# Graph layer and expert layer on one core: ScalarE's ring copy moved from one group behind to two groups behind

## The chip, the cores and the metric

The kernel runs on one core of a Trainium2 chip. The core has five engines with a queue each, which run side by side and meet only at semaphores: TensorE (PE, with its weight loads shown apart as PEld), VectorE (DVE), ScalarE (ACT), GpSimd (POOL) and SyncE (SP). The metric is the device time of one execution in microseconds (us), lower is better.

## The reference

`x` has 3,125 nodes of 256 numbers. There are 53,125 edges, sorted by their target node; each has a source node, one of 16 relations and a weight.

```python
def reference(x, src, dst, edge_type_16, edge_weight1, L0_gnn_weight, ...):
    # graph layer, on the layer-normalised x
    transformed = jnp.einsum('ni,rio->rno', h, weight)
    msg = transformed[rel_type, src] * norm
    out = jax.ops.segment_sum(msg, dst, num_segments=h.shape[0])
    ...
    x = x + _L0_gnn_ref(_layernorm(x, axis=-1), L0_gnn_weight, edge_weight1, src, dst, edge_type_16)
    # mixture of 8 experts, the best 2 of them for the whole batch, then a layer norm
    x = x + _L0_ffn_ref(_layernorm(x, axis=-1)[None], ...)[0]
    return x
```

## The kernel before

The graph layer first sums the weighted source rows for every pair of target node and relation, and only then multiplies by the 16 relation matrices. Edges are taken 128 at a time, three such tiles make a **group**, and there are 139 groups (`NGR`; the last has two tiles). For a group, numbered g from 0:

- GpSimd fetches the source rows of each tile by one indirect DMA into `gath` (L439), 12 tiles deep: it may be four groups ahead of the low parts (`lo_ready`).
- ScalarE multiplies the rows by the edge weight and rounds them: the high part `hi` (L577, function `split_hi`). It waits for the tile's gather (`gathered`) and for the sum of group g-2 (`summed`), since `hi` and `lo` hold two groups.
- VectorE makes the one-hot table `sel` (L851, `choose`) and what the rounding lost, `lo` (L857, `split_lo`).
- TensorE sums both parts into PSUM (L1200, `sum_group`), 12 matmuls. Two pairs of banks take turns, so the sum of group g waits until group g-2 has been copied out (`evacuated`), and for `sel` and `lo` of g.
- VectorE adds to the first node's columns what the ring already has for it (L867, `carry`). `carry(g)` waits for the sum of g and for the copy of g-1.
- ScalarE copies the group's window of nodes from PSUM into `ring`, a ring of 384 nodes (L590, `evacuate`), once `carry(g)` is done. Where the window goes over the ring's end, a second copy goes ahead of it (L589). That is so for 31 groups (`CROSSES`): 12 to 15, 29 to 32, 46 to 49, 63 to 66, 80 to 83, 97 to 100, 114 to 117 and 131 to 133.

Behind the sum of most groups, TensorE does a piece of the second product (L1222, `transform`): tiles of 128 nodes, 32 **units** of two matmuls each, into another bank. A plan fixed in the program gives each group its number of units (`PLAN`, at most 6): none for groups 0 to 3, two for group 9, none for group 10, two for groups 16, 22, 39, 56 and so on, four for groups 33, 50, 67, 84, 101 and 118, and six for nearly all others. The last 44 units follow the last group. When a tile is done, VectorE adds it to `x` and starts its layer norm; ScalarE takes a square root for it (L594, `root`, from three groups after the tile is done) and keeps a transposed copy (L600, `keep`). Behind the groups come the choice of experts and the expert layer (L1160 to L1162), which the change leaves alone.

Every engine's order is the order in which its code is written; nothing else moves it. VectorE does for each g: `sel(g)`, `lo(g)` in three parts, `carry(g-1)`. ScalarE does for each g: `hi(g)` in three parts, `root` where one is due, the ring copy of g-1, `keep` where one is due.

Of the kernel before, what the change touches and what calls it, by code (L numbers as in the profile page):

```python
# [35 lines left out]
NGR = -(-N_TILES // GT)  # L36
# [75 lines left out]
def gnn_ffn(nc, x_in, src_in, dst_in, rel_in, norm_in, w_in, wr_in, br_in, w1_in, b1_in, w2_in, b2_in,  # L112
# [7 lines left out]
    with ctx:  # L120
# [194 lines left out]
        def sums(g):  # L315
            return ps[:, 2 * (g % 2):2 * (g % 2) + 2, :]
# [212 lines left out]
        def _(act):  # L529
# [42 lines left out]
            def split_hi(gr):  # L572
                if gr >= 2:
                    act.wait_ge(summed, gr - 1)
                for j in tiles_of(gr):
                    act.wait_ge(gathered[j % (4 * GT)], 16 * (j // (4 * GT)) + 16)
                    nc.scalar.activation(hi[:, j % (2 * GT), :], gath[:, j % (4 * GT), :], ACT.Copy,  # L577
                                         scale=norm_flat[:, j:j + 1]).then_inc(hi_ready, 1)

            def evacuate(gr):  # L580
                n = GN_LAST if gr == NGR - 1 else GN
                window = sums(gr)[:, :, 0:n * N_RELS].rearrange("p h (n r) -> p h r n", r=N_RELS)
                at0 = act.value_load(place0[0:1, gr:gr + 1], min_val=0, max_val=RN - 1)  # L583
                act.wait_ge(carried if gr else summed, max(gr, 1))
                if TILES_BEFORE[gr]:
                    act.wait_ge(transformed, TILES_BEFORE[gr])
                if CROSSES[gr]:
                    at1 = act.value_load(place1[0:1, gr:gr + 1], min_val=FRONT - GN, max_val=FRONT - 1)  # L588
                    nc.scalar.activation(agg_before[:, :, :, bass.ds(at1, n)], window, ACT.Copy).then_inc(crossed, 1)  # L589
                nc.scalar.activation(agg[:, :, :, bass.ds(at0, n)], window, ACT.Copy).then_inc(evacuated, 1)  # L590

            def root(t):
                act.wait_ge(mv2_ready, t + 1)
                nc.scalar.activation(root2[:, t % 2:t % 2 + 1], mv2[:, t % 2, 1:2], ACT.Sqrt, bias=eps[:, 0:1]  # L594
                                     ).then_inc(root_ready, 1)

            def keep(t):
                act.wait_ge(xl_tp, t + 1)
                for h in range(KH):
                    nc.scalar.activation(acc[:, h, t * P:(t + 1) * P], bank[6][:, h * P:(h + 1) * P], ACT.Copy,  # L600
                                         accum_out=mean_sum[:, h, t:t + 1]).then_inc(xlt_ready, 1)

            for gr in range(NGR):
                split_hi(gr)
                if gr == 0:
                    act.wait_ge(places_ready, 1)
                for t in range(NT):
                    if gr == DONE_AT[t] + 3:
                        root(t)
                if gr > 0:  # L610
                    evacuate(gr - 1)
                if gr == 3:
                    act.wait_ge(b1_tp, 1)
                    nc.scalar.activation(b1t[:], bank[6][:, 0:N_EXPERTS * NF], ACT.Copy).then_inc(b1t_ready, 1)
                for t in range(NT):
                    if gr == DONE_AT[t] + 6:
                        keep(t)
            evacuate(NGR - 1)
            for t in range(NT):
                if DONE_AT[t] + 3 >= NGR:  # L620
# [735 lines left out]
```

## Time and profile before

| | us |
|---|---|
| median of 3 runs | 777.78 |
| lowest and highest of them | 776.93, 778.11 |
| the profiled execution's own time | 780.53 |
| its span, from the first instruction to the last | 778.6 |
| TensorE busy in the span | 715.5 (92%) |
| VectorE busy | 509.9 (65%) |
| ScalarE busy | 437.3 (56%) |
| GpSimd busy | 481.8 (62%) |

The profiled execution took 2.75 us more than the median, and 1.9 us of its time lie outside its span. Within the span, the first gather starts at 29.6 us, the sum of group 0 at 36.7, the sum of group 138 at 581.4, and the expert layer's products at 614.9. TensorE is busy for nearly all of what lies between 59 and 604 us; where it is not, and who keeps it waiting, is read from the timeline, the waits and the chain of work that ended last, since shares of busy time do not tell it.

### The profile page before, as it was taken

The page shows a single profiled execution, that of the slowest core. Times are in us where ns is not written, and L with a number is a line of the kernel's source. Part 1 is how long each engine was busy: PE and PEld are TensorE (multiplying, and loading weights), DVE is VectorE, ACT ScalarE, POOL GpSimd, SP SyncE. Part 2 cuts the span into 40 slices and gives each one's busy share as a digit, 9 for nine tenths or more (in the row PEclk, how much of TensorE's full clock was granted, in tenths as well). Part 3 has the DMA queues.
Part 4 walks back from the last instruction along what each step waited for, and adds up shares of the span by engine and source line. Part 5 has one row for each costly group of instructions (what it writes and reads, how often), then busy time and mean ns, then how long its engine had stood idle before and what let it go on. Part 6 is the DMA issues. An engine that isn't in the chain of part 4 may idle for free.

```text
span 778.6 us, 14523 instructions
## 1 busy us (share of the span) xinstructions
PE 715.5 (92%) x4571; PEld 663.1 (85%) x4571; DVE 509.9 (65%) x1211; ACT 437.3 (56%) x916; POOL 481.8 (62%) x513
## 2 busy tenths in 40 slices
PE   1189989999999999999999999999999599999993
PEld 1079879999998998999999999989998499999993
DVE  5566668857766765776776676577651667766773
ACT  4455665566656656666665666566550664553450
POOL 5477777777776777777777777777710162453441
PEclk9999999999999999999999999999999799999997
DMA  8963333333333333333333333333315100000001
GB/s 259 304 187 105 103 103 102 101 106 106 102 102 96 104 103 100 103 104 105 97 102 106 99 102 102 102 100 105 104 29 214 56 2 25 27 13 27 27 13 34
DMA packets 38607, 75.57 MB, mean 97 GB/s; under 512 B 7966, under 2 KB 22766, under 8 KB 38538
## 3 DMA queue, kind: packets, MB, share of 16 engines
q0 software_dynamic: 19968, 54.55, 24.2%
q1 hardware_dynamic: 18058, 19.34, 7.7%
q10 hardware_dynamic: 512, 0.85, 0.4%
q8 instruction: 32, 0.52, 0.3%
q14 instruction: 37, 0.30, 0.1%
HBM read 68.30 MB, written 6.41 MB: 96 GB/s over the span
## 4 chain that ended last, share of the span: by engine, by line
PE 81%; DVE 4%; ACT 4%; issue 3%; DMA 3%; ACTq 2%; POOL 1%; DVEq 1%; SPq 0%; POOLq 0%
PE ps L1222 40%; PE ps L1200 22%; PE ps L1160 6%; PE ps L1161 6%; PE ps L1162 6%; DVE lo L857 2%; DMA x<-in_x_dram 1%; ACT hi L577 1%; ACT xn L555 1%; POOL gath L439 1%; ACTq L583 1%; DMA gath<-xn_d,idx_col 1%; ACT ring L590 1%; ACTq L588 1%; PE ps L1231 1%
## 5 line engine op out<-in xcount | busy, mean ns | idle before, releaser
L439 POOL DMA_INDIRECT gath<-xn_d,idx_col x416 | 404.1, 971 | 141.7 <-issue 119.1
L1222 PE MATMUL ps<-w,ring 128*128 128x256 f32 (+1 forms) x1600 | 369.4, 380 | 0.0
L1222 PEld LDWEIGHTS ps<-w,ring 128*128 128x128 f32 (+1 forms) x1600 | 295.9, 190 | 35.7
L857 DVE SCALAR_TENSOR_TENSOR lo<-gath,norm_col,hi 128x256 fp32r<-128x256 f32 x416 | 183.7, 479 | 124.4 <-ACT hi L577 124.4
L1200 PE MATMUL ps<-sel,hi 128*128 128x176 f32 (+2 forms) x832 | 190.9, 311 | 23.1 <-DVE lo L857 22.6
L590 ACT ACTIVATE ring<-ps 128x896 f32 (+1 forms) x139 | 129.9, 935 | 145.7 <-DVE ps L867 145.3
L577 ACT ACTIVATE hi<-gath,norm_col 128x256 fp32r<-128x256 f32 x416 | 180.4, 502 | 14.8 <-DMA gath<-xn_d,idx_col 14.8
L1200 PE MATMUL ps<-sel,lo 128*128 128x176 f32 (+2 forms) x832 | 168.3, 284 | 0.0
L1200 PEld LDWEIGHTS ps<-sel,hi 128*128 128x128 f32 x832 | 136.6, 195 | 35.0 <-issue 27.9
L851 DVE TENSOR_TENSOR sel<-iota,ps 128x816 fp32r<-128x816 f32 (+1 forms) x139 | 138.1, 993 | 0.7 <-issue 0.4
L1200 PEld LDWEIGHTS ps<-sel,lo 128*128 128x128 f32 x832 | 131.0, 195 | 0.0
L687 ACT ACTIVATE g<-ps,b1s 128x256 f32<-128x256 f32 x104 | 43.4, 468 | 63.8 <-PE ps L1162 59.6
L1083 DVE TENSOR_TENSOR g_lo<-g,g_hi 128x512 fp32r<-128x512 f32 x52 | 49.4, 972 | 25.7 <-ACT g_hi L693 25.7
L867 DVE TENSOR_TENSOR ps<-ps,ring 128x32 f32<-128x32 f32 x138 | 29.8, 216 | 53.6 <-PE ps L1200 31.2
L589 ACT ACTIVATE ring<-ps 128x896 f32 x31 | 28.7, 927 | 59.2 <-DVE ps L867 59.2
L1160 PE MATMUL ps<-xs_hi,w_lo 128*128 128x256 f32 x208 | 60.2, 289 | 0.5 <-issue 0.5
L1161 PE MATMUL ps<-xs_lo,w_hi 128*128 128x256 f32 x208 | 59.9, 288 | 0.0
L1162 PE MATMUL ps<-xs_hi,w_hi 128*128 128x256 f32 x208 | 59.9, 288 | 0.0
L1160 PE MATMUL ps<-w_hi,g_lo 128*128 128x256 f32 x200 | 56.6, 283 | 0.0
L1161 PE MATMUL ps<-w_lo,g_hi 128*128 128x256 f32 x200 | 56.6, 283 | 0.0
L1162 PE MATMUL ps<-w_hi,g_hi 128*128 128x256 f32 x200 | 56.6, 283 | 0.0
L472 POOL TENSOR_TENSOR var_eps<-mv,eps 128x2 f32<-128x2 f32 (+1 forms) x13 | 2.5, 196 | 81.3 <-DVE mv L1102 81.3
(152 smaller groups left out, 585.9 us busy)
## 6 DMA issues: line engine op xcount, KB each, us to landing
gath<-xn_d,idx_col POOLq DMA_INDIRECT x416, 2.8
w<-in_L_gnn_weight_dram SPq DMA_DIRECT2D x16, 256.0 KB, 6.0
w_all<-in_L_ffn_W_dram SPq DMA_DIRECT2D x8, 512.0 KB, 7.0
out_dram<-o SPq DMA_DIRECT2D x11, 256.0 KB, 2.1
x<-in_x_dram SPq DMA_DIRECT2D x2, 640.0 KB, 7.9
xn_d<-xn SPq DMA_DIRECT2D x2, 640.0 KB, 3.4
w_raw<-in_L_ffn_W_dram SPq DMA_DIRECT2D x2, 512.0 KB, 4.1
x<-in_x_dram SPq DMA_DIRECT2D x1, 768.0 KB, 8.1
```

What stands on the lines that cost most here:

```text
L439: nc.gpsimd.indirect_dma_start(out=gath[:, slot, :], out_offset=None, in_=xn_d, in_offset=bass.IndirectOffsetOnAxis(ap=idx_flat[:, j:j + 1 ...
L577: nc.scalar.activation(hi[:, j % (2 * GT), :], gath[:, j % (4 * GT), :], ACT.Copy, scale=norm_flat[:, j:j + 1]).then_inc(hi_ready, 1)
L590: nc.scalar.activation(agg[:, :, :, bass.ds(at0, n)], window, ACT.Copy).then_inc(evacuated, 1)
L687: last = nc.scalar.activation(g[:, u % 2, v, :], bank[u][:, v * TG:(v + 1) * TG], ACT.Gelu, bias=b1s[:, q:q + 1])
L851: V.tensor_tensor(sel[:, gr % 2, 0:n, :], iota[:].unsqueeze(1).to_broadcast([P, n, WK]), win_flat[:, GT * gr:GT * gr + n].unsqueeze(2).to_ ...
L857: V.scalar_tensor_tensor(out=lo[:, j % (2 * GT), :], in0=gath[:, j % (4 * GT), :], scalar=norm_flat[:, j:j + 1], in1=hi[:, j % (2 * GT), : ...
L1083: V.tensor_tensor(g_lo[:, b, 2 * u:2 * u + 2, :], g[:, u % 2, :, :], g_hi[:, b, 2 * u:2 * u + 2, :].bitcast(F32), ALU.subtract).then_inc(g ...
L1160: mm(out_ap, a_lo, b_hi, start=first, stop=False)
L1161: mm(out_ap, a_hi, b_lo, start=False, stop=False)
L1162: return mm(out_ap, a_hi, b_hi, start=False, stop=last)
L1200: done = mm(sums(gr)[:, h, cols], part[:, j % (2 * GT), h * P:(h + 1) * P], sel[:, gr % 2, i, 0:n], start=first and part is hi, stop=last ...
L1222: done = mm(bank[4 + t % 2][0:n, 0:D], agg[:, h, r, col:col + n], w[:, r, h, :], start=k == 0, stop=k == UNITS - 1)
```

## The change

In ScalarE's loop over the groups, the ring copy behind `hi(g)` is that of group g-2 and no longer that of g-1. The copy of group 137 then stands behind the loop, ahead of that of group 138. No instruction is added or taken away on any engine, and the waits of each stay what they were.

```diff
                 for t in range(NT):
                     if gr == DONE_AT[t] + 3:
                         root(t)
-                if gr > 0:
-                    evacuate(gr - 1)
+                if gr > 1:
+                    evacuate(gr - 2)
                 if gr == 3:
...
                     if gr == DONE_AT[t] + 6:
                         keep(t)
+            evacuate(NGR - 2)
             evacuate(NGR - 1)
```

ScalarE's queue at the start of the loop, before. `gathered6` to `gathered8` are the three tiles of group 2; L583, L590 are the ring copy, and "waits summed" marks that of group 0:

```order
L577 ACTIVATE hi_136<-gath_135,norm_col_89 128x256 [waits gathered5]
L583 TENSOR_LOAD place0_95
L583 ISA x2
L590 ISA [waits summed]
L590 ACTIVATE ring_113<-ps 128x32x28
L577 ACTIVATE hi_136<-gath_135,norm_col_89 128x256 [waits gathered6,summed]
L577 ACTIVATE hi_136<-gath_135,norm_col_89 128x256 [waits gathered7]
L577 ACTIVATE hi_136<-gath_135,norm_col_89 128x256 [waits gathered8]
```

The same place after the change:

```order
L577 ACTIVATE hi_136<-gath_135,norm_col_89 128x256 [waits gathered5]
L577 ACTIVATE hi_136<-gath_135,norm_col_89 128x256 [waits gathered6,summed]
L577 ACTIVATE hi_136<-gath_135,norm_col_89 128x256 [waits gathered7]
L577 ACTIVATE hi_136<-gath_135,norm_col_89 128x256 [waits gathered8]
L583 TENSOR_LOAD place0_95
L583 ISA x2
L590 ISA [waits summed]
L590 ACTIVATE ring_113<-ps 128x32x28
```

The three high parts of group 2, each with its wait for a gather, have moved ahead of the ring copy of group 0.

ScalarE's queue at the first window that crosses the ring's end, group 12, whose copy is the pair L589 and L590. Before, it stands behind the high parts of group 13 (`gathered3` to `gathered5`):

```order
L577 ACTIVATE hi_136<-gath_135,norm_col_89 128x256 [waits gathered5]
L583 TENSOR_LOAD place0_95
L583 ISA x2
L588 TENSOR_LOAD place1_96 [waits transformed,carried]
L588 ISA x2
L589 ISA
L589 ACTIVATE ring_113<-ps 128x32x28
L590 ISA
L590 ACTIVATE ring_113<-ps 128x32x28
L577 ACTIVATE hi_136<-gath_135,norm_col_89 128x256 [waits gathered6,summed]
```

After the change, the pair of group 12 stands behind the high parts of group 14 (`gathered6` to `gathered8`):

```order
L577 ACTIVATE hi_136<-gath_135,norm_col_89 128x256 [waits gathered8]
L583 TENSOR_LOAD place0_95
L583 ISA x2
L588 TENSOR_LOAD place1_96 [waits transformed,carried]
L588 ISA x2
L589 ISA
L589 ACTIVATE ring_113<-ps 128x32x28
L590 ISA
L590 ACTIVATE ring_113<-ps 128x32x28
L577 ACTIVATE hi_136<-gath_135,norm_col_89 128x256 [waits gathered9,summed]
```

The wait for `carried` now meets a carry that was due a group earlier; the orders of VectorE, TensorE and GpSimd are the same in both programs.

## Rows read from the trace of the kernel before

**Rows 1.** Waits, whole span: engine, line, waited for, us in total, times, longest.
```profile
PE ps L1200 <- DVE lo L857: 22.6, 12, 14.6
```

**Rows 2.** Timeline of PE, sums of groups 15 to 18: start, us, instruction, [idle before].
```profile
96.67 0.43 PE L1200 MATMUL ps<-sel,hi 128*128 128x176 f32 x2 [0.43 <-DVE lo L857]
...
101.87 0.43 PE L1200 MATMUL ps<-sel,hi 128*128 128x176 f32 x2 [0.98 <-DVE lo L857]
...
106.51 0.43 PE L1200 MATMUL ps<-sel,hi 128*128 128x176 f32 x2 [2.13 <-DVE lo L857]
...
112.07 0.54 PE L1200 MATMUL ps<-sel,hi 128*128 128x176 f32 x2
```

**Rows 3.** Chain that ended last, one lap of groups 13 to 14: start, us, what.
```profile
93.00 0.23 DVE ps L867
...
93.89 0.07 ACT ring L589
...
94.71 0.18 ACT ring L590
...
95.50 0.51 ACT hi L577
96.04 1.11 DVE lo L857 x3
...
97.65 0.23 DVE ps L867
```

**Rows 4.** The same chain, a full group and what follows the waits.
```profile
68.68 2.59 PE ps L1222 x12
71.27 1.39 PE ps L1200 x12
...
108.15 4.28 PE ps L1222 x12
```

**Rows 5.** Windows: stretch, its us, busy us of PE, PEld, DVE, ACT, POOL, granted clock, DMA share, GB/s.
```profile
108.00:112.00 4.00, 4.00 (x13) 3.24 (x12) 3.40 (x8) 2.80 (x6) 3.09 (x4) 0.57 0.38 113
```

**Rows 6.** Timeline of PE at groups 33 and 34, and at group 119.
```profile
170.93 0.44 PE L1200 MATMUL ps<-sel,hi 128*128 128x176 f32 x2
...
174.42 0.43 PE L1200 MATMUL ps<-sel,hi 128*128 128x176 f32 x2
...
506.81 0.43 PE L1200 MATMUL ps<-sel,hi 128*128 128x176 f32 x2 [0.52 <-DVE lo L857]
```

**Rows 7.** Timeline of ACT: the start, then the first square root.
```profile
42.97 0.92 ACT L590 ACTIVATE ring<-ps 128x896 f32 x1 [0.38 <-issue]
...
46.04 0.51 ACT L577 ACTIVATE hi<-gath,norm_col 128x256 fp32r<-128x256 f32 x1 [0.71 <-DMA gath<-xn_d,idx_col]
...
81.30 1.29 ACT L577 ACTIVATE hi<-gath,norm_col 128x256 fp32r<-128x256 f32 x3
82.61 1.28 ACT L594 ACT_TABLE_LOAD   x1
83.90 0.29 ACT L594 ACTIVATE root<-mv,eps 128x1 f32<-128x1 f32 x1
```

**Rows 8.** Timeline of PE: the sums of groups 2 and 12.
```profile
44.94 0.70 PE L1200 MATMUL ps<-sel,hi 128*128 128x176 f32 x2 [0.50 <-DVE lo L857]
...
83.02 0.54 PE L1200 MATMUL ps<-sel,hi 128*128 128x176 f32 x2
```

**Rows 9.** Timeline of POOL: the last gathers of groups 12 and 23.
```profile
78.18 0.95 POOL L439 DMA_INDIRECT gath<-xn_d,idx_col  x1 [0.30 <-issue]
...
120.22 1.14 POOL L439 DMA_INDIRECT gath<-xn_d,idx_col  x1 [0.30 <-issue]
```

**Rows 10.** Line L439, whole span: count, ns min/median/max, first and last start; then us to landing.
```profile
L439 POOL DMA_INDIRECT gath<-xn_d,idx_col x416: 940/947/1204, 29.6 to 566.7; - x139
...
DMA to landing us min/median/max: 2.6/2.8/6.5
```

**Rows 11.** The same for the gathers issued from 120 to 124 us.
```profile
DMA to landing us min/median/max: 2.9/3.3/3.8
```

## The prediction

> **What bounds the kernel now.** I read four views in this order. The table of busy time says that TensorE is busy for 92% of the span, so only what keeps it idle, or slow, can be won between 59 and 604 us. The waits of TensorE name one cause in the groups: it waits for VectorE's low parts, 22.6 us in 12 waits, of which the longest, 14.6 us, is the first gather at the very start and stays [rows 1]. The timeline of PE shows where the rest lies: 0.43, 0.98 and 2.13 us ahead of the sums of groups 15, 16 and 17 [rows 2], and smaller ones elsewhere [rows 6]. The chain of work that ended last then says why. In groups 12 to 17 it does not run through TensorE but round a loop: carry at 93.00, the two ring copies at 93.89 and 94.71, the high parts at 95.50, the low parts at 96.04, the next carry at 97.65 [rows 3]. One lap takes 4.65 us. TensorE's own work for a group of six units is 1.39 + 2.59 = 3.98 us [rows 4]. So where a window crosses the ring's end, ScalarE and VectorE fall 0.67 us per group behind, and a group with few units (group 16 has two) then finds nothing ready.
>
> A full group costs 3.98 us, 12 summing matmuls at 0.117 us and 12 of the second product at 0.216. The groups 12 to 17 hold five groups of six units, one of two (1.40 + 4 x 0.216 = 2.26 us) and one transpose of 0.2 us: 22.4 us of work. They took 112.07 - 83.02 = 29.05 us [rows 2, 8]. The excess is **6.6 us**: waits, idle time too short to be shown, and 1.7 us of clock. Behind the idle time the granted clock was 0.57 from 108 to 112 us, in part the lower of its two levels, and 12 matmuls took 4.28 us in place of 2.59 [rows 4, 5].
>
> **What the change does to the loop.** `hi(g+1)` no longer waits behind the ring copy of g, hence not for `carry(g)`. Before, the lap was `hi(g)`, `lo(g)`, `carry(g-1)`, copy of g-1, `hi(g+1)`. Now the copy behind `carry(g-1)` is made one turn later, and the same lap spans two groups. What limits ScalarE is its own work. With a crossing that is three high parts (1.29), two copies 0.81 us apart and some 0.8 us until the next instruction starts, and 0.38 us from high part to copy [rows 3, 7]: 1.2 + 0.4 + 0.8 + 0.8 = 3.2 us, under the 3.98. VectorE's share, one-hot table, three low parts and a carry, I estimate from its busy time: 509.9 us in all, and under 3.4 us per group even if every one of them fell into the 139 groups. Neither holds TensorE back. I put the excess of groups 12 to 17 at zero, and the clock's part with it: idle time preceded the fall, and it goes.
>
> **What the change adds.** The sum of g needs the copy of g-2, and that copy now stands behind `hi(g)`, which waits for a gather. A queue that was never on TensorE's path is put on it: the sum of g can't start before the last gather of g has landed, plus high part 0.50, gap 0.38, copy 0.93 and about 0.05: **1.85 us** behind the landing, and **2.7 us** where the copy is a pair. GpSimd issues a gather every 1.25 us or more, and the median landing is 2.8 us later [rows 10]. I walked the groups with these figures, taking one copy at 0.93 us (the page's mean for L590 is 935 ns).
>
> - Start. The copy of group 0 moves from 42.97 behind the high part of 46.04 [rows 7], to 46.04 + 0.51 + 0.38 = 46.9, done at 47.9. The sum of group 2 starts there and not at 44.94 [rows 8]: 3.0 us late. The kernel before then loses time itself in groups 3 and 4 (a lap of 3.4 us each around work of 2.95), and by the sum of group 4 about 0.7 us of the delay are left.
> - Group 12. Its last gather is issued at 78.18 [rows 9] and lands at 81.0; the high part ends at 81.5. The first square root stands there as well, with 1.28 us for the table and 0.29 for itself [rows 7], then the gap and the copy: 81.5 + 1.3 + 0.3 + 0.2 + 0.93 = 84.3. The sum of 12 starts there, not at 83.02: **+1.3 us**. This floor is set by the gather, so it swallows the delay of the start as well. ScalarE's table load is followed by the root after 1.29 us, with no further gap. The Trainium skill, page "ScalarE: Activation LUTs", section "What ACT_TABLE_LOAD costs", puts a drain of about 1.38 us beside the load; by it the sum of 12 would be at 85.7 and the whole gain 1.4 us smaller. The trace disagrees, and I go by the trace.
> - Groups 12 to 18 with TensorE's own work alone: 84.3 + 22.4 = 106.7 for the sum of 18, where it was 112.07 [rows 2]. That is 6.6 - 1.3 = **5.3 us** earlier. On this way the gathers of 13 to 18 land 1.9 us or more ahead of need: GpSimd has a turn of 3.76 us against 3.98.
> - Group 23. TensorE would now start its sum at 125.1. The last gather is issued at 120.22 [rows 9]. Landing after 2.8 us it allows 124.9, so nothing is lost; after 3.8 us, the longest of that stretch [rows 11], 125.9. I book **0.7 us** lost for such late landings; before, 4 us or more of slack hid them all. Further on the slack should hold or grow slowly: GpSimd needed (566.7 - 29.6) / 415 = 1.294 us per gather, waits included [rows 10], 3.88 per group, and TensorE needs (581.4 - 112.07 - 2.9) / 120 = 3.89 with what the next paragraph takes off.
>
> **The later crossings.** Six times a group of four units (33, 50, 67, 84, 101, 118) comes behind four crossing groups and the next sum is late. The work is 1.40 + 8 x 0.216 = 3.12 us. From 170.93 to 174.42 it took 3.49 [rows 6]; 50, 84 and 101 look alike, 0.33 to 0.37 us each. Groups 67 and 118 lose 0.70 and 0.77 us, the latter with an idle 0.52 shown [rows 6]. That is 1.4 + 1.5 = **2.9 us**, all from the old loop, and I take it off.
>
> **What costs nothing, and why.** At the end, the copy of 138 must be there before tile 24. TensorE then still has 18 units of tile 23, 18 x 0.43 = 7.8 us, and two copies and a carry take 2.2. No value, byte or instruction changes.
>
> **The sum.** 5.3 - 0.7 + 2.9 = 7.5 us earlier at group 138; all behind it shifts along. Against the profiled execution's own 780.5 that is 773.0. The median was 2.75 us below it, so 777.8 - 7.5 = **770.3**.
>
> **The rivals.**
>
> - The gathers bind more than I think (half the gain). For it: at group 23 and again near 40 and 57 I find under 1 us of slack, and every late landing is lost for good, as TensorE has no reserve. A landing of 6.5 us is in the trace [rows 10]. Against it: nearly all landings are at 2.7 to 2.9. Price: five to eight more late landings of 0.7 us, a gain of 2 to 5 us, 772.8 to 775.8.
> - The laps were not the order's fault but ScalarE's and VectorE's work: nothing is won, the +1.3 at group 12 stays, 779.1, within a fifth of a per cent. Against it: the lap's 4.65 us hold the carry, a low part and the register loads of two engines one after the other [rows 3], which is time ScalarE spends waiting.
> - Slower. GpSimd becomes the bound and stretches. Its gathers last 947 ns at the median and up to 1,204 [rows 10], and more of them could be long once VectorE works at other moments beside them. It decides from where GpSimd's end, 566.7 + 0.9 now, passes some 577: 40 more long ones, 40 x 0.25 = 10 us. Were 80 more long, the last sum would start at 566.7 + 20 + 2.8 + 1.9 = 591, 10 us later than 581.4: 788. Against it: VectorE issues the same instructions at nearly the same rate. The Trainium skill speaks for the mechanism: page "GPSIMD Engine Reference", section "Key points", has GpSimd share its SBUF interfaces with VectorE, with contention when a VectorE instruction has two SBUF inputs, as the low parts have. Whether the long gathers are the ones beside them, no row here shows.
>
> **How the numbers follow.** Forecast case, a gain of 5.5 to 11 us: 0.60. Half the gain, 2 to 5.5 us: 0.22. Nothing won: 0.10. Slower: 0.05, and 0.03 for a loss of 1.6 us or more at the start that isn't recovered. The other end of the forecast case is 5.3 + 2.9 with no late landing, and 1.3 us more if the first root's place costs nothing: 9.5, plus 1 us for where the clock's fall and rise near 610 to 620 us happens to lie: 767.2. The upper end takes in most of the second case: 774.8. About 0.2% of this time, 1.6 us, can be told from no change. Of "nothing won" 0.01 ends as faster and 0.09 as the same. Faster: 0.60 + 0.22 + 0.01 = 0.83; same: 0.09; slower: 0.05 + 0.03 = 0.08.
>
> **What would show it right or wrong.** Right: no idle time ahead of the sums of groups 15 to 17 and no lower clock there; the sum of 18 near 106.7; the first wait of TensorE for the ring copy (L590) at groups 2 and 12; the carry waiting for the copy, not the copy for the carry; ScalarE's idle time now ending with gathers. Wrong: laps of 4.65 us in groups 12 to 17 as before; many waits of TensorE for L590 or L589; or GpSimd's last gather later than 566.7.

## The result, and the profile after

| | before | changed |
|---|---|---|
| median of 5 runs, us | 777.78 | 774.07 |
| lowest and highest | 776.93, 780.01 | 773.81, 776.99 |
| ratio, with its 95% interval | 1 | 0.9944 (0.9928 to 0.9960) |
| profiled execution, us | 780.53 | 776.99 |
| its span, us | 778.6 | 775.1 |

The medians differ by 3.7 us, the profiled executions by 3.5; by the ratio the change is worth 4.4 us (3.1 to 5.6). That is real, inside the range, and 0.5 to 0.6 of the 7.5 us that were forecast. Lines behind ScalarE's loop are one higher in the changed kernel: the sums are L1201, the second product L1223, the low parts L858, the carry L868.

Waits of the changed kernel, from 40 to 600 us: engine, line, what it waited for, us in total, times, longest.

```profile
DVE ps L868 <- PE ps L1201: 106.9, 79, 3.1
ACT hi L577 <- PE ps L1201: 79.1, 75, 1.9
ACT hi L577 <- DMA gath<-xn_d,idx_col: 53.3, 71, 3.3
DVE ps L868 <- ACT ring L590: 50.2, 41, 2.7
...
PEld ps L1201 <- ACT ring L590: 9.9, 7, 3.6
PE ps L1201 <- ACT ring L590: 7.6, 5, 3.3
...
PE ps L1201 <- DVE lo L858: 0.7, 1, 0.7
```

The same view of the kernel before:

```profile
ACT ring L590 <- DVE ps L867: 145.3, 107, 2.1
DVE lo L857 <- ACT hi L577: 117.5, 134, 2.5
...
PE ps L1200 <- DVE lo L857: 7.2, 10, 2.1
ACT hi L577 <- DMA gath<-xn_d,idx_col: 3.3, 5, 0.8
```

The main waits of the old lap have turned round. The copy L590 waited 145.3 us for the carry; now the carry waits for the copy, 50.2 us. TensorE's wait for low parts went from 7.2 us to 0.7 (the total of [rows 1] also holds what lies ahead of 40 us, the 14.6 us of the start in it). But TensorE has a wait that it did not have, 7.6 us for the ring copy, and ScalarE waits 53.3 us for gathers where it waited 3.3. Here is where those waits of TensorE lie.

Timeline of PE after: start, us, instruction, idle before it. These are the sums of groups 2, 11, 12, 15, 16, 17 and 18.

```profile
48.71 0.73 PE L1201 MATMUL ps<-sel,hi 128*128 128x176 f32 x2 [3.29 <-ACT ring L590]
...
80.55 0.46 PE L1201 MATMUL ps<-sel,hi 128*128 128x176 f32 x2 [1.00 <-ACT ring L590]
...
86.13 0.46 PE L1201 MATMUL ps<-sel,hi 128*128 128x176 f32 x2 [1.32 <-ACT ring L590]
...
98.23 0.55 PE L1201 MATMUL ps<-sel,hi 128*128 128x176 f32 x2
...
102.21 0.54 PE L1201 MATMUL ps<-sel,hi 128*128 128x176 f32 x2
...
105.96 0.46 PE L1201 MATMUL ps<-sel,hi 128*128 128x176 f32 x2 [1.14 <-ACT ring L590]
...
109.86 0.54 PE L1201 MATMUL ps<-sel,hi 128*128 128x176 f32 x2
```

The idle 0.43 and 0.98 us of [rows 2] ahead of groups 15 and 16 are gone. Ahead of group 17 it was 2.13 and is 1.14, with another releaser. Groups 11 and 12 have new idle time of 1.00 and 1.32 us. The clock did not fall; the window of [rows 5], after the change (same columns), has a granted clock of 1.00 in place of 0.57:

```profile
108.00:112.00 4.00, 4.00 (x26) 3.69 (x25) 3.58 (x12) 2.10 (x5) 3.09 (x4) 1.00 0.35 98
```

For a balance I counted, from the trace's records, what each group took above TensorE's own work (its sum, its units, a transpose where there is one). I call this the **excess**. Times are from the start of the first gather, which in these two executions was at 29.6 and 30.6 us. That 1.0 us lies ahead of everything that was changed; I take it for chance, as the other profiled kernels of this study with the same start had it anywhere from 28.2 to 30.9.

| us after the first gather | before | after | moved by | forecast |
|---|---|---|---|---|
| sum of group 5 | 29.4 | 28.9 | -0.4 | |
| sum of group 12 | 53.4 | 55.5 | +2.1 | +1.3 |
| sum of group 18 | 82.5 | 79.2 | -3.3 | -5.3 |
| sum of group 138 | 551.8 | 547.0 | -4.8 | -7.5 |

The 4.8 less the 1.0 of chance and 0.3 lost behind the groups is the 3.5 us of the profiled executions. The excess of groups 5 to 137 was 10.5 us and is 6.0. Before, it lay in groups 10, 12 to 17 and 33, 50, 51, 67, 84, 101, 118. After, it lies in groups 10, 11, 16 (1.35, 1.59, 1.48 us; an excess of group 16 shows ahead of the sum of 17) and in 58, 63 and 64 (1.6 together).

### The profile page after: what moved, and what is told of

The parts are those of the page before. It is cut to its first block, busy times and chain, and to the rows that moved or that the text cites. A ratio compares the mean times of both kernels' runs of the same rounds, so it can differ in the third digit from the quotient of the medians.

```text
span 775.1 us, 14523 instructions
## 1 busy us (share of the span) xinstructions
PE 710.9 (92%) x4571; PEld 661.7 (85%) x4571; DVE 500.4 (65%) x1211; ACT 455.0 (59%) x916; POOL 488.8 (63%) x513
## 4 chain that ended last, share of the span: by engine, by line
PE 81%; DMA 6%; POOL 4%; issue 3%; DVE 3%; ACT 2%; ACTq 0%; SPq 0%; POOLq 0%; DVEq 0%
PE ps L1223 39%; PE ps L1201 22%; PE ps L1161 6%; PE ps L1163 6%; PE ps L1162 6%; DMA gath<-xn_d,idx_col 4%; POOL gath L439 3%; DMA x<-in_x_dram 2%; ACT xn L555 1%; PE ps L1232 1%; DVE lo L858 1%; ACT ring L590 0%; ACT hi L577 0%; DMA xn_d<-xn 0%; DVE sel L852 0%
## 5 line engine op out<-in xcount | busy, mean ns | idle before, releaser
L439 POOL DMA_INDIRECT gath<-xn_d,idx_col x416 | 411.1, 988 | 134.2 <-issue 115.2
L1223 PE MATMUL ps<-w,ring 128*128 128x256 f32 (+1 forms) x1600 | 367.4, 379 | 0.0
L1223 PEld LDWEIGHTS ps<-w,ring 128*128 128x128 f32 (+1 forms) x1600 | 294.3, 189 | 35.1
L577 ACT ACTIVATE hi<-gath,norm_col 128x256 fp32r<-128x256 f32 x416 | 190.5, 502 | 145.6 <-PE ps L1201 79.1
L1201 PE MATMUL ps<-sel,hi 128*128 128x176 f32 (+2 forms) x832 | 191.3, 312 | 23.1 <-DVE lo L858 15.3
L858 DVE SCALAR_TENSOR_TENSOR lo<-gath,norm_col,hi 128x256 fp32r<-128x256 f32 x416 | 184.5, 476 | 25.1 <-ACT hi L577 24.9
L1201 PE MATMUL ps<-sel,lo 128*128 128x176 f32 (+2 forms) x832 | 168.2, 284 | 0.0
L1201 PEld LDWEIGHTS ps<-sel,hi 128*128 128x128 f32 x832 | 137.3, 195 | 32.1 <-issue 15.3
L590 ACT ACTIVATE ring<-ps 128x896 f32 (+1 forms) x139 | 129.3, 930 | 18.3 <-issue 13.6
L852 DVE TENSOR_TENSOR sel<-iota,ps 128x816 fp32r<-128x816 f32 (+1 forms) x139 | 138.0, 993 | 0.7 <-issue 0.4
L868 DVE TENSOR_TENSOR ps<-ps,ring 128x32 f32<-128x32 f32 x138 | 29.8, 216 | 157.3 <-PE ps L1201 106.9
L1201 PEld LDWEIGHTS ps<-sel,lo 128*128 128x128 f32 x832 | 131.0, 195 | 0.0
L1161 PEld LDWEIGHTS ps<-xs_hi,w_lo 128*128 128x128 f32 x208 | 41.1, 198 | 0.9 <-issue 0.9
```

The source lines that it names most:

```text
L439: nc.gpsimd.indirect_dma_start(out=gath[:, slot, :], out_offset=None, in_=xn_d, in_offset=bass.IndirectOffsetOnAxis(ap=idx_flat[:, j:j + 1 ...
L852: V.tensor_tensor(sel[:, gr % 2, 0:n, :], iota[:].unsqueeze(1).to_broadcast([P, n, WK]), win_flat[:, GT * gr:GT * gr + n].unsqueeze(2).to_ ...
L858: V.scalar_tensor_tensor(out=lo[:, j % (2 * GT), :], in0=gath[:, j % (4 * GT), :], scalar=norm_flat[:, j:j + 1], in1=hi[:, j % (2 * GT), : ...
L1161: mm(out_ap, a_lo, b_hi, start=first, stop=False)
L1201: done = mm(sums(gr)[:, h, cols], part[:, j % (2 * GT), h * P:(h + 1) * P], sel[:, gr % 2, i, 0:n], start=first and part is hi, stop=last ...
L1223: done = mm(bank[4 + t % 2][0:n, 0:D], agg[:, h, r, col:col + n], w[:, r, h, :], start=k == 0, stop=k == UNITS - 1)
```

## The experiments

The question is where the other half went. My theory, called theory G in the expectations, is that the copy, now behind a gather in ScalarE's queue, hangs on the gathers, and every late one is TensorE's loss. The rivals are that the old lap goes on in part, that the first square root's table load is to blame, or that the gathers merely became longer. "Excess" is that of groups 5 to 137, so it leaves out what is won or lost in the first five groups. Each ratio is against the kernel before, run on the same chip.

### How far behind: the copy among the three high parts

`e1` puts the copy of g-2 behind the second high part of g, `e2` behind the first. `split_hi` gets a slice of the three tiles. This is e2; e1 splits at 2.

```diff
-            def split_hi(gr):
-                if gr >= 2:
+            def split_hi(gr, part=slice(0, GT)):
+                if gr >= 2 and part.start == 0:
...
-                split_hi(gr)
+                split_hi(gr, slice(0, 1))
...
+                if gr > 1:
+                    evacuate(gr - 2)
+                split_hi(gr, slice(1, GT))
                 for t in range(NT):
                     if gr == DONE_AT[t] + 3:
                         root(t)
-                if gr > 1:
-                    evacuate(gr - 2)
```

> Edit: in the changed kernel the ring copy of g-2 stands behind the second of the three high parts of g, so that it waits for the second gather of g and not for the third. Theory G (the copy of g-2 now hangs on the last gather of g; TensorE's remaining excess of 6.0 us in groups 5 to 137 is that): the gather that counts lands 1.25 us earlier and the copy is 0.4 us nearer, so the waits for L590 nearly vanish, the excess falls to about 1.5 us and the time to about 770. The lap round ScalarE and VectorE comes back, shortened by two high parts, at 4.65 - 0.8 = 3.85 us in crossing groups, still under TensorE's 3.98. Rival O (what is left is ScalarE's own work in a turn, wherever the copy stands): no change, 774. Rival L (any lap through one group brings the old waits back): 776 or more.

> Edit: in the changed kernel the ring copy of g-2 stands behind the first high part of g. The lap of the crossing groups would be 4.65 - 0.4 = 4.25 us against TensorE's 3.98, so it loses 0.27 us per crossing group where the kernel before lost 0.67. Theory G: no waits for gathers, but about 0.4 of the old excess of groups 12 to 17 (6.6 us) comes back, some 2.5 us, and the six later places lose about 1: about 771.5 to 773. Rival O: 774. Rival L: nearly the kernel before, 777.

Measured: e1 773.03 us (771.66 to 774.85), ratio 0.9925 (0.9909 to 0.9940), excess 5.2. e2 772.18 us (771.04 to 774.47), ratio 0.9922 (0.9904 to 0.9940), excess 4.3. Against the changed kernel both are ahead, by 1.5 and 1.7 us by the ratios; the intervals overlap, so the order of the three rests on the profiles more than on the times. Of the gain, 1.3 and 1.2 us are there by the sum of group 5 (27.6 and 27.7 us after the first gather, where the changed kernel has 28.9), since group 2 no longer waits 3.29 us for its copy but 2.27 and 0.82. The rest is excess: 6.0, 5.2 and 4.3. e1 missed its expectation of 770 us and an excess of 1.5: it keeps 1.1 us in group 11 and 0.9 in group 16, and has 0.9 and 0.8 in groups 32 and 33, where the changed kernel has none. Even e2 keeps 1.9 us in group 16 and 1.1 in group 11.

### The old order up to group 11

```diff
-                if gr > 1:
+                if 0 < gr < 12:
+                    evacuate(gr - 1)
+                if gr > 12:
                     evacuate(gr - 2)
```

> Edit: the order of the kernel before up to group 11, that of the changed kernel from group 13 on (no copy is made in turn 12). Theory G: the waits of 1.35 and 1.59 us behind groups 10 and 11 fall to the 0.6 and 0 of before, and the late sum of group 2 goes: 2.3 us earlier at group 12. The gathers are not earlier, so a part of it is lost again at the next place with few units (groups 16, 22): about 772.5, with the sums from group 23 on as late as in the changed kernel or 1 us earlier. If the gathers don't bind there: 771.5. Rival O: the loss appears elsewhere in full, 774.

Measured: 774.93 us (773.05 to 775.90), ratio 0.9950 (0.9933 to 0.9967), excess 5.0. The forecast was 772.5; it missed. The sum of group 12 stood at 53.8 us after the first gather, 1.7 earlier than in the changed kernel. The sum of 17 stood at 74.9, only 0.4 earlier, and the sum of 18 at 80.5, 1.2 *later*. The line of its timeline of PE that answers (the sum of group 17; this execution started its first gather at another time):

```profile
103.34 0.46 PE L1203 MATMUL ps<-sel,hi 128*128 128x176 f32 x2 [1.92 <-ACT ring L590]
```

What was saved at group 12 is idle time ahead of 17, and here the idle time was followed by 3.4 us at the lower clock, which cost group 17 the 1.6 us that make the sum of 18 late. So the loss is not made by the new order's start. It is a floor that the gathers set at group 17, and being earlier at 12 only means waiting longer there. The traces show the floor itself: in all six runs in which the pair of copies stands behind the last high part at this place (the changed kernel, e3 and, below, e4, e5, e8 and e9), the sum of 17 starts 3.03 or 3.04 us after the landing of its last gather, whatever came before.

### The table load taken out

One square root of one element while ScalarE is idle, ahead of the groups, so that the table is loaded when the first real root comes.

```diff
             ln1_block(0)
+            act.wait_ge(ident_ready, 1)
+            nc.scalar.activation(warm[:, 0:1], ident[0:1, 0:1], ACT.Sqrt)
             act.wait_ge(meta_tp, 1)
```

> Edit: the changed kernel, with one square root of a single element on ScalarE ahead of the loop, so that the table for it is loaded while ScalarE waits for the first gathers, and not ahead of the copy of group 10. Theory G: the sum of group 12 starts 1.3 us earlier (counted from the first gather's start, 55.5 us in the changed kernel's profile, 54.2 then), but the sum of group 17 hangs on the late landing of the 54th gather through the pair of copies, so nothing of it is left at group 18: time 774, within 0.5 of the changed kernel. If the first root's place was a loss of its own, as the prediction counts it: 1.3 us less, 772.7.

> Edit: e2_one_tile_first with the table loaded early as well. e2 keeps an excess of 1.1 us at group 11 and 1.9 at group 16. Theory G: less hangs on gathers here, so part of the 1.3 us should stay: 771.5, 0.5 to 1 us under e2_one_tile_first. If groups 16 and 17 wait for the shortened lap and not for the table, no gain: 772.2.

Measured: e5 774.83 us (773.37 to 776.12), ratio 0.9945 (0.9928 to 0.9961). e6, the same beside e2's order, 773.01 us (772.13 to 774.62), ratio 0.9925 (0.9911 to 0.9940). Neither gains on its base; for e6 0.5 to 1 us had been expected. The table did what was priced: e5's sum of 12 stands at 54.3 us after the first gather, 1.2 earlier than the changed kernel's 55.5. But its sum of 18 stands at 79.5, and there the changed kernel has 79.2. Group 16's excess is 2.3 in place of 1.5. The gain at 12 is again eaten whole at 17, which rules out the table load as the cause.

### Shorter gathers, in either order

The indirect DMAs of L439 occupy GpSimd for 0.95 us, some for 1.0 to 1.2. In the kernel before 76 of 416 are over 1.0 us, and 73 of those overlap one of VectorE's low parts in time, as 182 of the other 340 do; in the changed kernel it is 90 of 91, and 173 of the other 325. These two kernels let the low parts read their second operand from PSUM, so that one of the two SBUF inputs is gone; the low parts' values are then wrong and everything after them. `e4` is the changed kernel with this, `e7` the kernel before.

```diff
-                                       scalar=norm_flat[:, j:j + 1], in1=hi[:, j % (2 * GT), :].bitcast(F32),
+                                       scalar=norm_flat[:, j:j + 1], in1=bank[7][:, 0:D],
```

> The changed kernel with one operand of the low parts taken from a PSUM bank in place of the high parts in SBUF, so that the instruction has one SBUF input; the low parts, and so all sums, have other values. Theory C (the long gathers are those that run beside the low parts' two SBUF reads): of the gathers over 1.0 us, 91 now, fewer than 15 are left, the mean falls from 988 to about 950 ns, GpSimd's turn from 3.88 to 3.76 us, its last gather starts near 551 in place of 567, and the waits of TensorE for L590 go except at groups 10 and 11: 770 to 771. Rival: the long gathers have another cause (their own addresses or the DMA queues): mean 988 as now, time 774.

> Edit: the kernel before, with the low parts' second operand read from PSUM as in e4_lo_reads_psum; the low parts and all sums have other values. There the gathers lie 4 us or more ahead of need. Theory G: they get shorter (mean near 950 ns in place of 971, under 15 long ones) and the time does not move: as the kernel before within 1 us. That separates the gain of e4 (3 to 4 us in the new order) from a gain by a quicker VectorE. Rival V (e4 was faster since the low parts themselves run better): 3 us below the kernel before here too.

The group of L439 on the page (busy us, mean ns, idle before), for the kernel before, the changed one, e4 and e7, in this order:

```profile
L439 POOL DMA_INDIRECT gath<-xn_d,idx_col x416 | 404.1, 971 | 141.7 <-issue 119.1
```
```profile
L439 POOL DMA_INDIRECT gath<-xn_d,idx_col x416 | 411.1, 988 | 134.2 <-issue 115.2
```
```profile
L439 POOL DMA_INDIRECT gath<-xn_d,idx_col x416 | 394.0, 947 | 142.3 <-issue 112.9
```
```profile
L439 POOL DMA_INDIRECT gath<-xn_d,idx_col x416 | 394.0, 947 | 151.6 <-issue 115.8
```

The long gathers vanish: 5 are left in e4, 2 in e7. The Trainium skill, page "GPSIMD Engine Reference", section "Key points", says that GpSimd shares its SBUF interfaces with VectorE, with contention when a VectorE instruction has two SBUF inputs. For the low parts the traces agree, and the price is 25 to 40 ns on the mean gather. They do not show it for every such instruction: the one-hot table (L852) reads two SBUF tables as well, both repeated by broadcast, and of the 89 gathers of the changed kernel that overlap it and no low part none is over 1.0 us. What this is worth depends on the order. e7: 778.65 us (777.24 to 780.15), ratio 0.9992 (0.9981 to 1.0003), 0.6 us. e4: 771.36 us (770.17 to 772.74), ratio 0.9908 (0.9888 to 0.9929), 2.8 us below the changed kernel's ratio, and an excess of 2.2 in place of 6.0. The same shorter gathers are worth nearly nothing in the old order and some 3 us in the new one, though the intervals of e4 and the changed kernel just touch. In e4's profile what TensorE still waits for behind the start is almost all ahead of the sum of group 17:

```profile
102.05 0.46 PE L1201 MATMUL ps<-sel,hi 128*128 128x176 f32 x2 [0.91 <-ACT ring L590]
```

### Slower gathers, in either order

A fill of eight columns, about 0.12 us, ahead of GpSimd's gathers: in one group of four (`e8`), in every group of the changed kernel (`e9`) and of the kernel before (`e10`).

```diff
                 nop_waits(pool)
+                after(nc.gpsimd.memset(ve1[:, 0:8], 0.0))
                 for j in tiles_of(gr):
```

> Edit: the changed kernel; GpSimd fills 8 columns of a table of its own and waits for it in every fourth group, some 0.3 us each, 35 times: about 10 us more on its queue by the end. Theory G: copies hang on gathers, so a good part of it reaches TensorE: 3 to 7 us more than the changed kernel, 777 to 781, with waits for L590 and L589 spread over the groups. If gathers have slack here as well: 774 to 775.

> Edit: the changed kernel, GpSimd's small fill of 0.12 us in every group and no longer in every fourth: 139 x 0.12 = 17 us more on its queue. Theory G (the sum of g can't start before a gather of g has landed and a copy has followed): GpSimd's turn of 3.88 us becomes 4.0, above TensorE's 3.89, so the last gathers come some 15 us later than in the changed kernel while the slack at the end was about 6: 8 us more, 782, and waits for L590 in most groups behind the 30th. If gathers don't hold the copies: 775.

> Edit: the same fill in every group of the kernel before. There GpSimd's 139 turns hold 14 us of waits for low parts, which the fill takes the place of, and gathers land 7 us or more ahead of their sums. Theory G: 0 to 3 us more than the kernel before. If the extra work costs both orders alike: 8 us more here too.

Measured: e8 774.90 us (774.13 to 776.66), ratio 0.9951 (0.9932 to 0.9970), within the interval of the changed kernel, where 777 to 781 had been expected: the dose was 4 us over all and not the 10 that were planned, and e8 says nothing. e9 781.08 us (779.14 to 781.97), ratio 1.0021 (1.0010 to 1.0032), 6.0 us above the changed kernel. e10 780.64 us (778.54 to 782.38), ratio 1.0021 (1.0007 to 1.0035), 1.6 us above the kernel before. So the same 0.12 us per group takes away the whole gain of the change and more. Both kernels have one more line ahead of the gathers, so the lines below are one higher than in the kernel that each was made from. Waits of e9, whole span:

```profile
ACT hi L578 <- DMA gath<-xn_d,idx_col: 135.2, 162, 9.8
DVE ps L869 <- ACT ring L591: 99.6, 99, 2.4
...
PEld ps L1202 <- ACT ring L591: 13.7, 15, 3.7
...
PE ps L1202 <- ACT ring L591: 8.8, 6, 3.4
```

and of e10:

```profile
ACT ring L591 <- DVE ps L868: 145.2, 107, 2.1
...
PE ps L1201 <- DVE lo L858: 23.9, 13, 15.4
...
ACT hi L578 <- DMA gath<-xn_d,idx_col: 15.8, 9, 10.5
```

e10's waits are those of the kernel before, with one more. In e9 ScalarE waits 135 us for gathers and TensorE's waits are for the copy behind them. They are few: the expectation of waits in most groups behind the 30th did not come true. Of e9's excess of 10.4 us 2.9 lie in group 10, 2.5 in group 16, and 1.6 in group 17, where its profile has 3.4 us at the lower clock. This is the strongest pair: the new order has made TensorE sensitive to gathers, the old one was much less so.

### The lap shortened without a copy behind a gather

If the lap carry, copy, high part, low part, carry was the fault, it can be cut on VectorE's side as well. ScalarE stays as it was before, and VectorE makes the carry of g-1 behind the *first* low part of g in place of the third.

```diff
+                if gr > 1:
+                    carry(gr - 1)
                 split_lo(tiles[1])
...
-                if gr > 1:
-                    carry(gr - 1)
```

`e12` has e2's order on ScalarE and the carry ahead of the third low part.

> Edit: the kernel before with ScalarE's order untouched; on VectorE the carry of g-1 stands behind the first of the three low parts of g, in place of behind the third. It shortens the same lap from the other side, by two low parts: 4.65 - 0.8 = 3.85 us in crossing groups, under 3.98, and puts no copy behind a gather. Theory G: the excess of groups 12 to 17 mostly goes and nothing new comes: 779.2 less 7 to 9, 770 to 772. If the lap is not what counts: 779.

> Edit: e2_one_tile_first with the carry of g-1 ahead of the third low part of g. The lap of e2, 4.25 us by the sum, becomes 3.85. Theory G: the 2.6 us that e2 still loses at groups 15 to 17 go for the most part, the 1.1 at group 11 stay: about 770. If those 2.6 us come from the pair of copies behind a gather and not from the lap: 772.

Measured: e11 **770.51** us (769.63 to 771.45), ratio 0.9884 (0.9866 to 0.9902). e12 772.04 us (771.04 to 772.53), ratio 0.9907 (0.9891 to 0.9924). By the ratios e11 beats the kernel before by 9.0 us and the changed one by some 4.7. TensorE's wait for low parts, from 40 to 600 us:

```profile
PE ps L1200 <- DVE lo L857: 2.6, 5, 0.9
```

and its timeline of PE at the sum of group 17:

```profile
100.07 0.43 PE L1200 MATMUL ps<-sel,hi 128*128 128x176 f32 x2 [0.65 <-DVE lo L857]
```

After the first gather, the sum of 18 stands at 75.9 us (before 82.5, changed 79.2) and the sum of 138 at 542.7 (551.8, 547.0). It also has more long gathers, 112, mean 987 ns, and over the whole span ScalarE waits 138.8 us for gathers. That a late one now delays one low part, and not the copy and the sum behind it as well, is my reading of the order; the traces show only that no wait of TensorE for a copy is left.

Not all of this is the loop of the crossing groups. By the sum of group 5, e11 is 3.1 us ahead of the kernel before (26.2 against 29.4) and 2.7 ahead of the changed one. The idle 1.36 and 0.45 us ahead of the sums of groups 3 and 4 are gone, and so is the 3.29 us wait of the changed kernel's group 2; group 4 itself, the same matmuls everywhere, took 4.46 us here, 5.55 in the kernel before and 6.83 in e7's profile, which no run here explains. From group 5 on, e11's excess of 4.4 us is no better than e2's 4.3, and it has 1.3 us in group 11 and 0.7 in group 10. So the cut on VectorE wins over the copy behind the last gather, at the start and behind it, but over e2's copy behind the first gather it wins in the first five groups only.

In the profiled executions e12 is level with e11 (sum of 138 at 542.6, excess 3.0 against 4.4); their intervals overlap, and the 1.5 us between the medians is not explained. Against e2, groups 15 to 17 lose 1.5 us in place of 2.6, so the lap was a part of what e2 lost there and the pair of copies behind a gather may be the rest. The expected 770 us were missed; from the sum of 138 to the end e12 takes 197.7 us where e2 takes 196.8.

## Why the prediction came out at twice the gain

- **The lap is the cause of the old excess: right.** Idle time and low clock of groups 15 to 17 as well as the late sums behind the six four-unit groups are gone, as forecast. That the *order* made them, not ScalarE's or VectorE's work, e11 shows from the other side. The rival "nothing won" is out. One figure beside it is wrong: 509.9 us of VectorE over 139 groups are 3.67 us, not under 3.4; that is still less than 3.98, so nothing hung on it.
- **The clock's 1.7 us: gone as forecast, in part by luck.** The granted clock stays at 1.00 through 108 to 112 us. But idle time of 1.9 to 2.2 us ahead of the sum of 17 did not always bring the fall: it did in the profiles of the kernel before, e3, e9 and e10, and did not in those of e5 and e7. These are e7's sum of 17 and its window of the same stretch:

```profile
108.01 0.43 PE L1200 MATMUL ps<-sel,hi 128*128 128x176 f32 x2 [2.13 <-DVE lo L857]
...
108.00:112.00 4.00, 3.99 (x25) 3.71 (x25) 3.07 (x8) 2.27 (x5) 2.56 (x4) 1.00 0.35 98
```

So 1.6 us of the old excess is there in some executions of the old order and not in others. What decides it no run here shows.

- **The start: right.** The sum of group 2 moved from 44.94 to 48.71 us, 2.7 of it beyond the later first gather; by the sum of group 5 it is 0.4 us ahead.
- **Group 12: the mechanism right, the size off.** +1.3 was forecast, +2.1 measured, as I took this floor from gathers of the kernel before. After the change groups 10 and 11 have an excess of 1.35 and 1.59 where the kernel before had 0.58 and none: the gathers of groups 6 to 12 go at 3.93 us a group, with 6 long ones of 21 where there were 2, not at the 3.76 that I used. The table load costs its 1.2 us (e5).
- **Groups 13 to 18: this is the step that failed.** I wrote that their gathers land 1.9 us or more ahead of need and booked no loss. The sum of 17 lost 1.5 us. Two terms were too small. The last gather of group 17 landed not 2.8 but 4.0 us after its issue, and behind it the way to the sum was 3.03 us, not 2.7:

The chain that ended last, of the changed kernel: start, us, what.

```profile
98.89 4.04 DMA gath<-xn_d,idx_col
102.95 0.28 ACT hi L577
103.25 0.15 ACTq L583
...
103.55 0.27 ACTq L588
103.85 0.15 ACTq L588
...
104.17 0.07 ACT ring L589
...
104.99 0.93 ACT ring L590
105.96 1.66 PE ps L1201 x12
```

The gap from high part to a pair of copies is 0.71 us, since two place registers are loaded, where I took the 0.38 of a single copy. Both terms together are 1.6 us, about all that this place lost. And there was no slack to take them. By the prediction's own figures the sum of 17 stands at 106.7 - 3.98 = 102.7 us and its last gather lands at 78.18 + 5 x 3.76 + 2.8 = 99.8, so that behind the 2.7 us of a pair 0.2 us are left, not 1.9. In the old order this gather landed after 2.7 us, and 6.6 us ahead of its sum; late landings of up to 4.9 us elsewhere cost nothing there. e3 and e5 show that this floor takes whatever is won ahead of it.

- **Late landings further on: too small.** 0.7 us was booked at group 23, where none was lost; groups 58, 63 and 64 lost 1.6. The six later places paid: 3.0 us of excess vanished where 2.9 was forecast. Hence 1.6 us from group 18 to 138 in place of 2.2.
- **The slower case: its mechanism is real, its price was not.** The long gathers are those beside VectorE's low parts (e4, e7), and the change made 15 more of them, not 40 or 80, so GpSimd's last gather moved from 566.7 to 567.2 us, and counted from the first gather it came no later. In truth the time went the way of the first rival, half the gain, which I had given 0.22: by late and slower gathers that the new order can't hide.

The sum by measured terms: 3.3 us at group 18 and 1.6 behind it make 4.8 in the groups; less 0.3 behind them and 1.0 for the first gather, 3.5.

## What to carry to other kernels

When a lap through several engines is longer than the work it feeds, list every place where it can be cut, and prefer the cut that puts nothing behind a transfer: moving the carry on VectorE gave 9.0 us by the ratio, moving the copy behind three gathers 4.4, behind the first one 6.1. About a third of those 9.0 us lay in the first five groups, so look at the start for itself. An in-order queue joins what stands in it, so a step moved past a waiting instruction inherits that wait's whole tail. Price that wait by the late landings, not the median, put the full path behind it, register loads included, in the sum, and work out the slack group by group: here the one with little work ahead of it had none.

## What the runs showed of the hardware

- **Late landings come at a fairly regular distance.** Where the trace has the landing (it lacks more than half of them in the changed kernel), a gather lands 2.8 us after its issue at the median, but now and then one takes 3.3 to 4.9. In the changed kernel, behind the start, these are the gathers numbered 53, 69, 101, 116, 131, 164 and 179; by the wait of the high part, 86, 194 (5.3 us) and 211 belong to them. That is one in about 16, or about every 20 us; further on most lie at multiples of that distance, with gaps in the record. The kernel before has late ones at other numbers (71, 119, 135, 152, 169, 183). Number 53 (counted from 0) is the last of group 17, and took 3.7 to 4.3 us in all eight kernels with the changed order whose traces have its landing. What causes them no run here shows. The gathers issued from 96 to 101 us; the landing shown, 4.0 us, is that of number 53, for which ScalarE waited:

```profile
L439 POOL DMA_INDIRECT gath<-xn_d,idx_col x5: 942/946/1069, 95.0 to 100.2; - x5
...
DMA to landing us min/median/max: 4.0/4.0/4.0
```

- **A gather takes 0.95 us of GpSimd, up to 1.2 beside a low part of VectorE with two SBUF inputs.** The mean went from 988 to 947 ns when one input came from PSUM.
- **The table load costs its own 1.28 us and no more.** In the timeline of ACT of the changed kernel the root follows at once, and with the load taken off the path the sum of 12 came 1.2 us earlier (e5):

```profile
83.68 1.28 ACT L594 ACT_TABLE_LOAD   x1
84.98 0.29 ACT L594 ACTIVATE root<-mv,eps 128x1 f32<-128x1 f32 x1
```
